# State products of a chunked state-space layer as three passes over rounded parts, the parts held in y's buffers

## The edit

The four state products become three fp32r passes each: `b_hi` times the high part of the scaled x, `b_lo` times the high part, `b_hi` times the low part. VectorE writes the scaled x into two of the gate's buffers (`gz[:, 2]` and `gz[:, 3]`); ScalarE rounds it into y's buffers (`y_hi` for the first half of the heads, `y_lo` for the second); VectorE subtracts and writes the low part into `xdd`. B is rounded by the copy that was there, and VectorE subtracts its low part. Waits guard the shared buffers, and several decays, the second and third state addition and the tanh of z's third part change their places in the engines' orders.

```diff
+        xdd = sb("xdd", [P, C, D_INNER], F32R)
-        b_tok = sb("b_tok", [P, C, D_STATE])
+        b_hi = sb("b_hi", [P, C, D_STATE], F32R)
+        b_lo = sb("b_lo", [P, C, D_STATE], F32R)
+        xdd_raw = [gz[:, 2 + b, :].rearrange("p (c d) -> p c d", c=C) for b in range(2)]
+        xdd_hi = [t[:, :, :].rearrange("p j t -> p (j t)").rearrange("p (c d) -> p c d", c=C) for t in (y_hi, y_lo)]
...
 GpSimd, grow_ct
+                elif i == 3:
+                    pool.wait_ge(S["xddlo_done"], n * QT + QT)
...
 ScalarE
             def z_tanh(n, u, first_tile):
+                if u >= 2:
+                    act.wait_ge(S["xddlo_done"], n * QT + u + 1)
...
+            def y_high(n, u, first_tile=False, last_tile=False):
                 act.wait_ge(S["y_done"], n * 4 + u + 1)
+                if u < 2:
+                    act.wait_ge(S["st_done"], n * 4 + (1 if last_tile else 2))
...
+            def state_high(n, m, first_tile):
+                act.wait_ge(S["xdd_done"], n * QT + m + 1)
+                if not first_tile:
+                    act.wait_ge(S["out_done"], C * n)
+                cols = slice((m % 2) * 2 * P, (m % 2 + 1) * 2 * P)
+                nc.scalar.activation(xdd_hi[m // 2][:, :, cols], xdd_raw[m % 2], ACT.Copy)\
+                    .then_inc(S["xddhi_done"], 1)
...
 ScalarE, body
                 conv_in(n, 2, first_tile)
                 if not first_tile:
-                    decay(n, 4)
+                    decay(n, 3)
...
-                    decay(n, 5)
+                    decay(n, 4)
...
                 if first_tile:
                     first_step([4])
+                else:
+                    decay(n, 5)
...
                 conv_tanh(n, 7, first_tile)
+                state_high(n, 0, first_tile)
+                state_high(n, 1, first_tile)
                 decay(n, 7)
...
+                state_high(n, 2, first_tile)
+                state_high(n, 3, first_tile)
                 if not last_tile:
                     decay(n + 1, 1)
+                z_tanh(n, 2, first_tile)
+                if not last_tile:
                     decay(n + 1, 2)
                     round_x(n + 1)
-                z_tanh(n, 2, first_tile)
-                y_high(n, 0, first_tile)
+                y_high(n, 0, first_tile, last_tile)
                 z_tanh(n, 3, first_tile)
-                if not last_tile:
-                    decay(n + 1, 3)
-                y_high(n, 1, first_tile)
+                y_high(n, 1, first_tile, last_tile)
...
 VectorE
+                def into_xdd():
+                    if m >= 2:
+                        dve.wait_ge(S["xddlo_done"], n * QT + m - 1)
+                    elif not first_tile:
+                        dve.wait_ge(S["sq_done"], 4 * n)
+                        dve.wait_ge(S["ylo_done"], 4 * n)
+                    nc.vector.tensor_tensor(xdd_raw[m % 2].rearrange("p c (h d) -> p c h d", d=HEAD), pair_x,
+                                            per_head(D_DT_TAIL), ALU.mult).then_inc(S["xdd_done"], 1)
...
+                into_xdd()
                 nc.vector.tensor_tensor(out(xd), pair_x, per_head(D_DT), ALU.mult).then_inc(S["xd_done"], 1)
+
+            def state_low(n, m, first_tile):
+                dve.wait_ge(S["xddhi_done"], n * QT + m + 1)
...
-                nc.vector.tensor_tensor(out(xdd), pair_x, per_head(D_DT_TAIL), ALU.mult).then_inc(S["xdd_done"], 1)
+                nc.vector.tensor_tensor(xdd[:, :, m * 2 * P:(m + 1) * 2 * P], xdd_raw[m % 2], xdd_hi[m // 2][:, :, cols].bitcast(F32), ALU.subtract)\
+                    .then_inc(S["xddlo_done"], 1)
+
+            def b_rest(n, first_tile):
...
+                nc.vector.tensor_tensor(b_lo[:, :, :], b_ps.rearrange("p (c d) -> p c d", d=P), b_hi[:, :, :].bitcast(F32),
+                                        ALU.subtract).then_inc(S["b_low"], 1)
...
 VectorE, mask_g
+                b_rest(n, first_tile)
...
 VectorE, y_low
+                if u < 2:
+                    dve.wait_ge(S["st_done"], n * 4 + past)
...
 VectorE, body
                 by_head(n, 1, first_tile)
+                state_low(n, 0, first_tile)
+                state_low(n, 1, first_tile)
                 mask(n, 1)
...
                 by_head(n, 2, first_tile)
+                if not last_tile:
+                    add_state(n, 1)
                 by_head(n, 3, first_tile)
+                state_low(n, 2, first_tile)
+                state_low(n, 3, first_tile)
...
-                if not last_tile:
-                    add_state(n, 1)
                 add_y(n, 0)
                 z_gate(n, 1)
                 add_y(n, 1)
+                add_state(n, 2, last_tile)
                 add_y(n, 2)
-                add_state(n, 2, last_tile)
...
 TensorE
             def x_pair(n, m, first_tile):
...
-                    pe.wait_ge(S["xdd_done"], n * QT + m - 1)
+                    pe.wait_ge(S["xd_done"], n * QT + m - 1)
...
             def new_state(n, i, last_tile=False):
                 c, h = CH[i]
-                pe.wait_ge(S["xdd_done"], n * QT + 2 * (h + 1))
+                pe.wait_ge(S["xddlo_done"], n * QT + 2 * (h + 1))
...
-                    pe.wait_ge(S["b_copied"], n + 1)
+                    pe.wait_ge(S["b_low"], n + 1)
...
-                nc.tensor.matmul(state_ps[:, :], b_tok[:, c, :], xdd[:, c, half(h)],
-                                 start=True, stop=True).then_inc(S["st_done"], 1)
+                parts = [(b_hi, xdd_hi[h][:, c, :]), (b_lo, xdd_hi[h][:, c, :]), (b_hi, xdd[:, c, half(h)])]
+                for j, (b, x) in enumerate(parts):
+                    last = nc.tensor.matmul(state_ps[:, :], b[:, c, :], x, start=(j == 0), stop=(j == 2))
+                last.then_inc(S["st_done"], 1)
...
             def units(n, h, first_tile, last_tile=False):
-                pe.wait_ge(S["xdd_done"], n * QT + i + 2)
+                pe.wait_ge(S["xd_done"], n * QT + i + 2)
```

More of the change, by code:

```diff
@@ L994, in ssm_phase @@
         xd = places[1].rearrange("p (c d) -> p c d", c=C)
-        xdd = places[2].rearrange("p (c d) -> p c d", c=C)
+        xs = places[2].rearrange("p (j t) -> p j t", t=T)
         acc = places[3].rearrange("p (b t) -> p b t", b=2)
@@ L998, in ssm_phase @@
         ct_grown = sb("ct_grown", [P, 2, HALF, P])
-        xs = sb("xs", [P, XT, T])
+        xdd = sb("xdd", [P, C, D_INNER], F32R)
         bt = sb("bt", [P, T])
         ct = sb("ct", [P, T])
-        b_tok = sb("b_tok", [P, C, D_STATE])
+        b_hi = sb("b_hi", [P, C, D_STATE], F32R)
+        b_lo = sb("b_lo", [P, C, D_STATE], F32R)
         gm = sb("gm", [P, C, P])
@@ L1025, in ssm_phase @@
             proj_done acc_done tap_done tanh_done conv_done
-            b_turned pair_done b_copied g_done gm_done xd_done xdd_done
+            xddhi_done xddlo_done b_low b_turned pair_done b_copied g_done gm_done xd_done xdd_done
             relu_done exp_done lm_done z_done tz_done gz_done ct_done
@@ L1334, in squares @@
                 nc.scalar.activation(squared(u), gz[:, u, :], ACT.Square).then_inc(S["sq_done"], 1)
-            def y_high(n, u, first_tile=False):
+            def y_high(n, u, first_tile=False, last_tile=False):
                 act.wait_ge(S["y_done"], n * 4 + u + 1)
+                if u < 2:
+                    act.wait_ge(S["st_done"], n * 4 + (1 if last_tile else 2))
                 if u >= 2:
@@ L1368, in b_copy @@
                     act.wait_ge(S["st_done"], 4 * n)
-                nc.scalar.activation(b_tok[:, :, :], b_ps.rearrange("p (c d) -> p c d", d=P), ACT.Copy)\
+                nc.scalar.activation(b_hi[:, :, :], b_ps.rearrange("p (c d) -> p c d", d=P), ACT.Copy)\
                     .then_inc(S["b_copied"], 1)
+            def state_high(n, m, first_tile):
[5 more added lines that the diff above has]
+                    .then_inc(S["xddhi_done"], 1)
             def body(n, first_tile, last_tile):
@@ L1500, in by_head @@
                         dve.wait_ge(S["ssq_done"], n)
+                into_xdd()
                 nc.vector.tensor_tensor(out(xd), pair_x, per_head(D_DT), ALU.mult).then_inc(S["xd_done"], 1)
+            def state_low(n, m, first_tile):
+                dve.wait_ge(S["xddhi_done"], n * QT + m + 1)
+                cols = slice((m % 2) * 2 * P, (m % 2 + 1) * 2 * P)
                 if m == 0 and not first_tile:
                     dve.wait_ge(S["st_done"], 4 * n)
-                nc.vector.tensor_tensor(out(xdd), pair_x, per_head(D_DT_TAIL), ALU.mult).then_inc(S["xdd_done"], 1)
+                nc.vector.tensor_tensor(xdd[:, :, m * 2 * P:(m + 1) * 2 * P], xdd_raw[m % 2], xdd_hi[m // 2][:, :, cols].bitcast(F32), ALU.subtract)\
+                    .then_inc(S["xddlo_done"], 1)
+            def b_rest(n, first_tile):
+                dve.wait_ge(S["b_copied"], n + 1)
+                if not first_tile:
+                    dve.wait_ge(S["st_done"], 4 * n)
+                nc.vector.tensor_tensor(b_lo[:, :, :], b_ps.rearrange("p (c d) -> p c d", d=P), b_hi[:, :, :].bitcast(F32),
```

(9 more changed lines are left out.)

## The computation

```python
x = xBC[..., :D_INNER].reshape(b, L, NHEADS, HEADDIM)
B = xBC[..., D_INNER:D_INNER + D_STATE]
C = xBC[..., D_INNER + D_STATE:]
...
decay_states = jnp.exp(A_cum[:, :, :, -1:] - A_cum)
states = jnp.einsum('bcln,bhcl,bclhp->bchpn', B, decay_states, x)
...
new_states = jnp.einsum('bhzc,bchpn->bzhpn', decay_chunk, states)
states = new_states[:, :-1]
Y_off = jnp.einsum('bcln,bchpn,bhcl->bclhp', C, states, sdo)
```

## The kernel as it stood

| | before |
|---|---|
| median of three runs | 2319.38 us |
| profiled execution, its own time | 2322.92 us |
| span of its trace | 2321.2 us |
| TensorE matmul busy | 2268.8 us (98%) |
| TensorE weight load busy | 1958.8 us (84%) |
| VectorE busy | 1858.2 us (80%) |
| ScalarE busy | 1426.4 us (61%) |
| GpSimd busy | 1170.0 us (50%) |
| DMA | 301.48 MB, 130 GB/s mean |

### One profiled run, no edit

One profiled execution on the slowest core, in us unless ns is written; L12 is line 12 of the kernel. 1 busy time (PEld: TensorE's weight loads), 2 busy tenths in 40 slices (PEclk: granted clock), 3 DMA queues, 4 the chain that ended last, 5 costly groups with the idle time before them and its releaser, 6 DMA issues.

```text
span 2321.2 us, 50677 instructions
## 1 busy us (share of the span) xinstructions
PE 2268.8 (98%) x16508; PEld 1958.8 (84%) x16508; DVE 1858.2 (80%) x3391; ACT 1426.4 (61%) x3223; POOL 1170.0 (50%) x927
## 2 busy tenths in 40 slices
PE   6999999999988999999999999999999999999998
PEld 4777777777777898999989899988988998898897
DVE  6887878787878888877888887888878788888876
ACT  4555555556566666666666666666666666666663
POOL 2434334343314556555555655555565555556555
PEclk9999999999999999999999999999999999999999
DMA  6232323233243443433344443334444333344431
GB/s 211 102 126 94 133 94 130 97 115 112 95 152 111 148 160 135 152 119 119 119 142 159 137 156 119 119 119 137 160 141 155 120 119 119 133 161 144 149 126 55
DMA packets 158652, 301.48 MB, mean 130 GB/s; under 512 B 26528, under 2 KB 65440, under 8 KB 158112
## 3 DMA queue, kind: packets, MB, share of 16 engines
q1 hardware_dynamic: 158624, 301.13, 38.5%
HBM read 230.80 MB, written 70.29 MB: 130 GB/s over the span
## 4 chain that ended last, share of the span: by engine, by line
PE 69%; DVE 1%; ACT 1%; issue 0%; POOL 0%; POOLq 0%; ACTq 0%; DVEq 0%
PE s_proj L1669 27%; PE s_out L1669 15%; PE s_state_ps L1737 5%; PE s_state_ps L1669 4%; PE s_g_ps L1669 4%; PE s_pair L1725 3%; PE s_pair L1748 3%; PE s_out L1748 3%; PE s_out L1758 2%; PE s_pair L1758 2%; PE s_g_ps L1711 1%; PE s_pair L1783 0%; ACT ahead_w_in_raw L1319 0%; PE s_g_ps L1704 0%; DVE ahead_w_in_raw L1472 0%
## 5 line engine op out<-in xcount | busy, mean ns | idle before, releaser
L1669 PE MATMUL s_proj<-ahead_x_split,ahead_front 128*128 128x260 f32 (+1 forms) x5376 | 717.1, 288 | 4.3 <-PEq L44 3.2
L1669 PEld LDWEIGHTS s_proj<-ahead_x_split,ahead_front 128*128 128x128 f32 x5376 | 672.0, 190 | 26.0 <-issue 18.4
L1472 DVE SCALAR_TENSOR_TENSOR ahead_w_in_raw<-s_proj,ahead_taps,ahead_w_in_raw 128x256 f32<-128x256 f32 x960 | 456.5, 481 | 174.0 <-ACT ahead_w_in_raw L1297 154.7
L1192 POOL TENSOR_TENSOR s_ct_grown<-s_ct_grown,s_ct 128x1024 f32<-128x1024 f32 x128 | 305.8, 2400 | 88.0 <-DMA s_ct_grown<-grow_rows 84.3
L1319 ACT ACTIVATE ahead_w_in_raw<-ahead_w_in_raw,s_cum 128x128 f32<-128x128 f32 x1024 | 325.1, 389 | 40.7 <-DMA ahead_w_in_raw<-cum_rows 40.4
L1297 ACT ACTIVATE ahead_w_in_raw<-s_proj,ahead_tap_bias,ahead_taps 128x256 f32<-128x256 f32 x320 | 179.8, 562 | 240.5 <-PE s_proj L1669 136.5
L1307 ACT ACTIVATE s_xs<-ahead_w_in_raw 128x256 f32<-128x256 f32 x320 | 129.4, 415 | 129.1 <-DVE ahead_w_in_raw L1472 128.4
L1669 PE MATMUL s_out<-s_wo_hi,s_y_hi 128*128 128x512 f32 x512 | 203.7, 398 | 1.9 <-DVE s_y_lo L1538 1.9
L1669 PE MATMUL s_out<-s_wo_hi,s_y_lo 128*128 128x512 f32 x512 | 203.1, 397 | 0.0
L1669 PE MATMUL s_out<-s_wo_lo,s_y_hi 128*128 128x512 f32 x512 | 202.4, 395 | 0.0
L1218 POOL TENSOR_TENSOR s_gz<-s_xs,s_gz 128x512 f32<-128x512 f32 x128 | 166.1, 1308 | 67.9 <-DVE s_xs L1532 67.5
(11 more groups left out here) (188 smaller groups left out, 4558.7 us busy)
## 6 DMA issues: line engine op xcount, KB each, us to landing
ahead_w_in_raw<-cum_rows SPq DMA_DIRECT2D x128, 512.0 KB, 5.1
s_ct_grown<-grow_rows SPq DMA_DIRECT2D x128, 512.0 KB, 5.8
ahead_x_raw<-xh_cols SPq DMA_DIRECT2D x32, 520.0 KB, 4.1
ahead_x_raw<-xl_cols SPq DMA_DIRECT2D x32, 520.0 KB, 5.2
xh_cols<-ahead_front SPq DMA_DIRECT2D x16, 1024.0 KB, 4.4
xl_cols<-ahead_x_split SPq DMA_DIRECT2D x16, 1024.0 KB, 6.8
s_gate<-gate_rows SPq DMA_DIRECT2D x32, 512.0 KB, 7.3
s_residual<-in_L_attn_u SPq DMA_DIRECT2D x32, 512.0 KB, 8.3
```

What stands on the lines that cost most here:

```text
L1192: nc.gpsimd.tensor_tensor(v, v, ct[:, c * P:(c + 1) * P].unsqueeze(1).to_broadcast([P, HALF, P]), ALU.mult)\
L1472: nc.vector.scalar_tensor_tensor(acc[:, q % 2, :], proj_ps[q % 2][:, t + 1:t + 1 + T], taps[:, j, t:t + 1], acc[:, q % 2, :], ALU.mult, AL ...
L1669: last = nc.tensor.matmul(out, a(k), b(k), start=(k == 0 and j == 0), stop=(k == blocks - 1 and j == 2))
```

## Timing with the edit

Run time went up by 2.3%.

The kernel after takes 2374.85 us (median of four runs, 2366.50 to 2376.52) against 2318.82 us for the kernel before on the same chip: a ratio of 1.0232, 95% interval 1.0207 to 1.0258. It is 56 us slower. The profiled execution took 2376.52 us, with a span of 2374.8 us.

The account below looks back on a forecast made before the run. TensorE was taken to bound the second phase; its saving of about 0.8 us per tile was more than taken back by both chains, leaving about +0.25 us per tile, 8 us in all: 2327 us, range 2302 to 2346 us.

Parts of the forecast that it names:

- TensorE runs without a gap, so the change pays only if the new work stays behind it: Second phase, repeated tile: TensorE has no gap, so the new VectorE and ScalarE work must stay behind it to pay.
- Three passes save about 0.8 us per tile, 25 us: TensorE's four state products: 0.70 us instead of 0.95 each, up to 0.25 saved per product, about 0.8 us per tile.
- The last two subtractions, 0.6 us apart, end in time for a wait of 0.7 us ahead of the third state product: VectorE's last two subtractions end near 1532.7; TensorE could start the third state product at 1532.0, so waits about 0.7 us.
- ScalarE's last rounding ends near 1531.5: ScalarE, before two decays, a tanh and the next x's rounding: its last rounding of scaled x ends near 1531.5 us.
- The ScalarE chain of decays, rounding of the next x and tanh delays the next tile's second projection by 0.25 us: Last z tanh starts near 1538.3 instead of 1536.99; second projection is released near 1539.65, where 1539.4 keeps the old pace.

## Afterwards

### Why the prediction was right about the sign and wrong about the size

The forecast was 2327 us, 0.35% slower than before, with a range of 2302 to 2346 us. Measured were 2374.85 us, 2.3% slower and outside that range. Point by point:

- "TensorE runs without a gap, so the change pays only if the new work stays behind it": right. The kernel before repeats its tile every 50.86 us without a wait; in the kernel after TensorE waits 48.0 us in all for the subtracted parts, in 31 tiles.
- "Three passes save about 0.8 us per tile, 25 us": right in kind, too large. With the three passes alone, and no rounding or subtracting of parts, the kernel took 2300.15 us, 18.7 us less, and the tile 0.63 us less. The sum had compared 0.95 us for the third product with three bare passes of 0.70 us; in the same place, ahead of the same products, the passes take 0.79 us. Four times its 0.25 us would be 1.0 us, and it gave no working for the 0.8.
- "The last two subtractions, 0.6 us apart, end in time for a wait of 0.7 us ahead of the third state product": this step failed. The place was right, the wait was 1.55 us on the mean, 1.62 us in the tile read. The sum gave the two 1.2 us; they took 2.27 us in that tile. The first of them took 1.67 us instead of 0.68 because it stood until GpSimd's product of grown C, 2.39 us long and released by a transfer, was over; in each of the 30 repeated tiles it ended 0.55 us after that product. The sum took VectorE's rows as if GpSimd were not there, though the trace of the kernel before has this product from 1529.55 to 1531.96 us, across the 1531.5 us at which the sum lets the subtractions begin. By that row the collision would have cost some 0.3 us (an estimate: the end of the product and 0.55 us, less the end of a subtraction from 1531.5); it cost 1.0 us because the product itself came later, 9.80 us after the tile's first state product instead of 8.78 (medians), as its rows landed later. The start of the subtractions came out right by luck. With the two tiles laid over each other at their first state product it was at 1531.55 us, since VectorE's products ahead of it came some 0.5 us sooner than in the sum and ScalarE's rounding some 0.5 us later.
- "ScalarE's last rounding ends near 1531.5": it ended at 1532.0 us on that scale. It sat behind a decay that waited 3.07 us for its rows, and VectorE idled 0.48 us. Putting the third rounding ahead of that decay left the wait as it was (48.5 us in all), because the subtraction then only stood longer behind GpSimd.
- "The ScalarE chain of decays, rounding of the next x and tanh delays the next tile's second projection by 0.25 us": right as a mechanism, but it did not show, since TensorE came later by more than that. Yet by the forecast's own figures its loss came from this chain alone: after the saving of 0.8 us, a wait of 0.7 us would have left the tile 0.1 us shorter. That the sign came out right is in part luck. The chain showed once seven of eight heads of GpSimd's third product were left out and the third rounding came sooner (2337.65 us): moving one decay out of that chain then took off 15.8 us (2321.84 us), 0.56 us per tile.
- Not foreseen: in ten tiles the granted clock fell to the 1.2 GHz level behind the wait; these tiles were 2.1 us longer on the mean, 0.5 us of it a longer wait.

The main cause of the 56 us is the collision of VectorE's last two subtractions with GpSimd's third product of grown C, ahead of the third state product. With seven eighths of that GpSimd product left out the kernel took 2341.45 us, 33.4 us less, of which some 20 us go with the half-clock tiles. Starting GpSimd's product only after the subtractions gave 2369.90 us: the subtractions were back at 0.69 us and their wait fell from 48.0 to 17.1 us, but 33.0 us appeared as a wait for grown C, and at full clock the tile grew from 51.88 to 52.31 us. Both must be done before TensorE gets there, and they don't run side by side.

From the passes alone to the change the steps are: 2300.15, 2321.84 (what is left of VectorE's and ScalarE's new work, 21.7 us), 2337.65 (the ScalarE chain, 15.8 us), 2341.45 (the rounding behind the decay, 3.8 us, where the runs of the two kernels overlap), 2374.85 (GpSimd, 33.4 us). The kernel of 2321.84 us ran on another chip than those of 2300.15, 2337.65 and 2341.45; the kernel before took 2320.34 us on the one and 2318.84 us on the other. The steps were measured in this order only; in another order single ones could differ.

The Trainium skill, page "SBUF — State Buffer", section "Who interferes with whom", says that a VectorE instruction with two inputs in SBUF contends with a GpSimd instruction that reads SBUF, and that the shared pair of ports over which they contend is an exclusive lock. The trace agrees: the subtraction, with both inputs in SBUF, ended 0.56 us after GpSimd's product, which was over at 1514.06 us. VectorE's product with one input in PSUM took its normal 0.68 us beside the same GpSimd product.

### What to carry to other kernels

Before VectorE work with two SBUF operands is put ahead of a deadline, look what GpSimd runs in that stretch, and add the rest of its instruction, not only the new work's own length. An order that a wait mends on one engine can cost the same on the other if both results are due at the same place: first find a stretch where one of them has slack. And where a change brings several new chains, the longest hides the others; a chain that doesn't show in the trace of after can still be the next limit.

### What the runs showed of the hardware that was not expected

- VectorE and GpSimd took turns: a masking of 1024 columns took 1.96 us instead of 1.21, a subtraction of 512 columns 1.67 instead of 0.68 and up to 2.69 us, each ending after GpSimd's instruction. It went the other way too: in the kernel before a GpSimd product of 512 columns that began during a masking took 1.91 us instead of 1.04, and so in 30 tiles. With GpSimd's instruction cut to an eighth, 46 subtractions took 0.675 to 0.695 us.
- Waits of much the same length had two prices. After 1.90 us of waiting in one tile, and after 1.75 us in two others, TensorE ran some 3 us at the 1.2 GHz level; after 2.23 us in another tile it went on at full clock. With one rounding moved on ScalarE the waits came to 48.5 us instead of 48.0 us, and yet the time was 11.7 us less, with three such tiles instead of ten. So the length of the wait alone does not decide it; what else does was not tested.
